# Keys and values of three chains placed by on-chip DMAs, products that begin with the high halves, a longer warm-up, and a new order of calls

## The chip, the cores and the metric

The kernel runs on the 8 cores of one Trainium2 chip. Each core gets 16 of the 128 graphs (1024 rows of 256 numbers) and works alone; nothing is exchanged. The metric is the time of the slowest core, in microseconds (us).

## The reference

One transformer block followed by two graph-attention layers, on 128 graphs of 64 nodes with 256 features:

```python
nx = ln(x, ln1_g, ln1_b)
q, k, v = nx @ wq + bq, nx @ wk + bk, nx @ wv + bv        # 8 heads of 32
scores = q k^T / sqrt(32) + where(adj > 0, 0.1 * adj * adj, -inf)
x1 = x + softmax(scores) v @ wo + bo
x2 = x1 + gelu(ln(x1, ln2_g, ln2_b) @ w1 + b1) @ w2 + b2  # hidden width 1024
for l in range(2):                                         # two graph layers
    q, k = x Wq[l]^T + bq[l], x Wk[l]^T + bk[l]            # width 128
    attn = softmax(where(adj == 0, -1e10, q k^T / sqrt(128)))
    x = ln(x + attn x Wc[l]^T, ln_g[l], ln_b[l])
```

## The kernel before

**Tiles and chains.** The 1024 rows of a core are cut into four chains (`g` = 0 to 3) of 256 rows, that is 4 graphs or 2 tiles of 128 rows. Each chain has two banks of TensorE's accumulator; its 28 jobs (`JOBS`) take them in turn, and a job may begin only when the job two before it has been copied out (`wait_empty`, the semaphores `filled` and `drained`).

**Products in split precision.** Every weight product is made of three products of 128x128 by 128x256 (`product`, L286): an operand is stored as a rounded high half and the rest as a low half, and hi*hi, lo*hi and hi*lo are added. So before a product the data must be copied as high half (ScalarE, ACT) and the rest taken as low half (VectorE, DVE). TensorE waits for both halves (`wait_split`), and then takes, for each chunk of 128 rows of the weight, the three products one after the other. A call such as `a_qk(g, w)` or `m_up(g, k)` is twelve of these; `m_down(g, t)` is twenty-four.

**First layer of a chain.** DVE takes the statistics of the rows (`norm_stats`, `norm_join`), GpSimd (POOL) the reciprocal root and the normalised rows (`normalise`, L904 to L916), TensorE turns them (`a_turn`), ACT scales and rounds (`a_full`, `a_hi`), DVE takes the low half (`a_lo`). Then queries, keys and values (`a_qk`, `a_v`). The keys go into a tile `kT` that holds four heads side by side with zeros between; each head's block is copied by an instruction of its own that covers 32 partitions, two heads on ACT (L661) and two on DVE (L1125), so eight instructions a chain. The values go to `v2` in four instructions of 64 partitions on ACT (L674). Scores, softmax (add, max, shift on DVE, exp on ACT, sum and reciprocal on DVE, scaling on POOL), turned probabilities, values, output product, residual; then the MLP (`m_turn`, `m_up` x4 with `m_gelu`, `m_down` x2), then the graph layers (`l_...`).

**Order.** There is no scheduler: each engine runs a list of calls written out by hand at the end of its block, in order, and waits at semaphores. A late input of one call holds up all that stand behind it on that engine. SyncE (SP) issues the loads in its order; the later weights `w2` and `w_net1` wait until the buffers that they overwrite have been read. TensorE's list begins with 14 warm-up products on the identity, `a_turn(0)`, 6 more, then `fold_bv` (a small product of a bias with the output weight) and `a_turn(1)`, and only then the queries of chain 0. The rows of x and adj are loaded as two rows of 1 KB (x) and eight rows of 256 bytes (adj) for each partition.

## Time and profile before

| | us |
|---|---|
| median of 3 runs | 165.58 (165.18 to 177.24) |
| profiled execution | 165.21 |
| its span, slowest core (core 6) | 163.3 (cores 162.1 to 163.3) |
| TensorE busy | 143.7 (88%) |
| VectorE, ScalarE, GpSimd busy | 101.0, 108.3, 87.6 |
| mean granted clock of TensorE, core 6 | 0.962 |

The span is the stretch from the first to the last instruction of the core; the profiled execution's own time is 1.9 us longer. TensorE's busy time includes overlap: one product is 0.28 us long in the trace, but the next starts 0.12 us after it. So its speed is read from the starts of successive products, and its idle time from the gaps.

### The profile page before, as it was taken

Reading aid. Unit: us, or ns where it says so; the run is one execution under the profiler, and the core shown is the slowest. Engines: PE = TensorE matmul, PEld = TensorE weight load, DVE = VectorE, ACT = ScalarE, POOL = GpSimd, SP = SyncE. Lnnn points to the kernel's source line nnn. Section 1 sums busy time; section 2 is a strip of 40 time slices with the busy share of each in tenths; the row PEclk is TensorE's granted clock in tenths of the full one; section 3 lists DMA queues with packets and bytes.
Section 4 is the critical chain, followed back from the end, with each engine's and each line's share of the span. In section 5 each row is a group of like instructions: output and inputs, shape, how many; then the busy total and the mean of one; then the engine's idle time right before and its main releaser. Section 6 shows DMA issues by size and latency. Waiting matters only on the chain.

```text
span 163.3 us, 3309 instructions; the slowest of 8 cores (162.1 to 163.3 us)
## 1 busy us (share of the span) xinstructions
PE 143.7 (88%) x1212; PEld 131.8 (81%) x1212; DVE 101.0 (62%) x256; ACT 108.3 (66%) x251; POOL 87.6 (54%) x124
## 2 busy tenths in 40 slices
PE   6961999999996996999999999999999999999600
PEld 6951998599774895999999999999999899988300
DVE  0249699699999973853264051123657794786694
ACT  3070769997987899976264356999582679877500
POOL 8737049085968695399959904103305320229961
PEclk9997589999999999999999999999999999999985
DMA  4989352000000016000000000000000000000113
GB/s 117 233 230 325 123 178 86 0 4 6 0 0 4 0 16 245 0 0 4 0 0 4 0 0 0 4 2 0 2 4 0 0 4 0 0 0 4 64 64 128
DMA packets 4303, 7.56 MB, mean 46 GB/s; under 512 B 1472, under 2 KB 3520, under 8 KB 3904
## 3 DMA queue, kind: packets, MB, share of 16 engines
q1 hardware_dynamic: 4288, 7.35, 14.6%
q8 instruction: 10, 0.16, 0.4%
q14 instruction: 5, 0.04, 0.1%
HBM read 6.30 MB, written 1.05 MB: 45 GB/s over the span
## 4 chain that ended last, share of the span: by engine, by line
PE 68%; DVE 15%; ACT 7%; POOL 4%; issue 3%; DVEq 0%; POOLq 0%; ACTq 0%
PE bank L286 50%; PE bank L294 4%; PE bank L467 4%; PE bank L312 4%; DVE kT L1125 2%; POOL scratch L916 2%; PE bank L362 2%; PE bank L449 2%; DVE st L1089 2%; DVE scratch L1138 2%; ACT L703 2%; DVE share L1152 2%; DVE res L1234 1%; ACT scratch L636 1%; DVE top L1142 1%
## 5 line engine op out<-in xcount | busy, mean ns | idle before, releaser
L944 POOL TENSOR_TENSOR hT_lo<-scratch,hT_hi 128x512 fp32r<-128x512 f32 x8 | 10.4, 1296 | 24.3 <-ACT hT_hi L709 24.3
L904 POOL TENSOR_SCALAR rstd<-mv 128x2 f32<-128x2 f32 x16 | 4.1, 258 | 31.4 <-DVE mv L1098 31.0
L286 PE MATMUL bank<-xT_hi,w_hi 128*128 128x256 f32 x64 | 18.7, 292 | 1.3 <-ACT scratch L703 1.3
L703 ACT ACTIVATE scratch<-bank,cols 128x256 f32<-128x256 f32 x32 | 13.4, 471 | 8.1 <-DVE hT_lo L1188 4.1
L286 PE MATMUL bank<-w_hi,hT_hi 128*128 128x256 f32 x64 | 18.6, 291 | 0.0
L286 PE MATMUL bank<-w_lo,hT_hi 128*128 128x256 f32 x64 | 18.1, 283 | 0.0
L286 PE MATMUL bank<-xT_lo,w_hi 128*128 128x256 f32 x64 | 18.1, 283 | 0.0
L286 PE MATMUL bank<-w_hi,hT_lo 128*128 128x256 f32 x64 | 18.1, 283 | 0.0
L286 PE MATMUL bank<-xT_hi,w_lo 128*128 128x256 f32 x64 | 18.1, 283 | 0.0
L1089 DVE BATCH_NORM_STATS2 st<-res 128x6 f32<-128x256 f32 x32 | 11.8, 417 | 4.4 <-DMA res<-x 4.1
L286 PEld LDWEIGHTS bank<-xT_hi,w_hi 128*128 128x128 f32 x64 | 12.2, 191 | 1.8 <-issue 1.7
L1104 DVE TENSOR_TENSOR xT_lo<-bank,xT_hi 128x512 fp32r<-128x512 f32 x12 | 8.2, 682 | 8.3 <-ACT xT_hi L716 6.3
L286 PEld LDWEIGHTS bank<-w_hi,hT_hi 128*128 128x128 f32 x64 | 12.2, 191 | 0.2
L286 PEld LDWEIGHTS bank<-w_hi,hT_lo 128*128 128x128 f32 x64 | 12.3, 192 | 0.0
L286 PEld LDWEIGHTS bank<-xT_hi,w_lo 128*128 128x128 f32 x64 | 12.3, 192 | 0.0
L286 PEld LDWEIGHTS bank<-w_lo,hT_hi 128*128 128x128 f32 x64 | 12.3, 192 | 0.0
L286 PEld LDWEIGHTS bank<-xT_lo,w_hi 128*128 128x128 f32 x64 | 12.2, 191 | 0.0
L908 POOL TENSOR_TENSOR rstd<-rstd,minus_half 128x2 f32<-128x2 f32 x16 | 11.7, 730 | 0.5
L742 ACT ACTIVATE le<-scratch,ltop 64x64 f32<-64x64 f32 x32 | 11.1, 346 | 1.2 <-DVE ltop L1209 0.9
L938 POOL TENSOR_TENSOR scratch<-scratch,share 128x512 f32<-128x512 f32 x8 | 9.1, 1140 | 5.1 <-DVE share L1156 5.1
L636 ACT ACTIVATE scratch<-bank,cols 128x256 f32<-128x256 f32 x8 | 4.1, 558 | 11.7 <-PE bank L294 11.5
L920 POOL TENSOR_TENSOR res<-res,rows 128x512 f32<-128x512 f32 x8 | 10.7, 1337 | 0.1
(117 smaller groups left out, 498.7 us busy)
## 6 DMA issues: line engine op xcount, KB each, us to landing
res<-x SPq DMA_DIRECT2D x4, 256.0 KB, 8.6
raw_a<-w_qkvo SPq DMA_DIRECT2D x2, 512.0 KB, 7.1
raw_b<-w SPq DMA_DIRECT2D x1, 1024.0 KB, 13.5
raw_a<-w SPq DMA_DIRECT2D x1, 1024.0 KB, 6.2
raw_b<-w_net SPq DMA_DIRECT2D x1, 1024.0 KB, 5.6
out<-res SPq DMA_DIRECT2D x8, 128.0 KB, 1.8
rows<-row_vectors SPq DMA_DIRECT2D x1, 768.0 KB, 12.0
scratch<-adj SPq DMA_DIRECT2D x1, 256.0 KB, 11.8
```

The costliest lines, as they stand in the source:

```text
L286: last = mm(dst, lhs(t, a), rhs(t, b), start=(n == 0), stop=(n == len(parts) - 1))
L294: last = nc.tensor.transpose(dst[:, c * ROWS + t * P:c * ROWS + (t + 1) * P], src[:, t, c * P:(c + 1) * P], ident[:])
L312: mm(bank[7][:, 0:P], ident[:], ident[:], start=True, stop=True)
L467: last = mm(dst[:, t * D:(t + 1) * D], lpT[g][:, t], lxw[g][:, t], start=True, stop=True)
L703: last = nc.scalar.activation(hf[g][:, k % 2, at], src[:, at], ACT.Gelu, bias=col["b1"][:, f:f + 1])
L742: last = nc.scalar.activation(le[at, g, t, at], ls[g][at, t], ACT.Exp, bias=ltop[at, g, t:t + 1], accum_out=lshare[at, g, t:t + 1])
L908: nc.gpsimd.tensor_tensor(rstd[:, g], rstd[:, g], minus_half[:], ALU.pow).then_inc(rstd_ready[g], 1)
L920: nc.gpsimd.tensor_tensor(res[:, g], res[:, g], row.rearrange("p (t d) -> p t d", t=1) .to_broadcast([P, TILES, D]), ALU.add).then_inc(don ...
L938: nc.gpsimd.tensor_tensor(e, e, spread(share[:, g, t]), ALU.mult).then_inc(p_ready[g], 1)
L944: nc.gpsimd.tensor_tensor(h[1], hf[g][:, k % 2], h[0].bitcast(F32), ALU.subtract)\
L1089: last = nc.vector.bn_stats(st[:, g, t], res[:, g, t])
L1104: tt(dst, src, hi.bitcast(F32), ALU.subtract).then_inc(is_drained(g, job), 1)
```

## The change

Six things, all in one edit:

1. The loads: x and adj are laid out by the host so that each partition reads one piece of 2 KB. x of chain 2 is loaded ahead of adj.
2. Keys of chains 1 to 3: ACT copies them with two instructions over 128 partitions into a flat buffer (`k_flat`), and SP issues four DMAs that place the heads in `kT`. Values of chains 1 to 3: one ACT copy into `v_flat` (the space of `le`), then four DMAs. Chain 0 is copied as before. The wait of every move stands on SP's queue, in the order shown below. The values' columns are reordered (head index innermost), so that the weight load of `a_values` reads every fourth number of `v2`.
3. Products take hi*hi and hi*w_lo for all chunks first and the products with the late low half at the end; TensorE waits for the high half first, and for the low half only between the two parts.
4. Warm-up: 17 products before `a_turn(0)` and 8 behind it; then the queries and keys of chain 0 come first, and `a_turn(1)` and `fold_bv` behind them.
5. The split of wq, wk, wv, wo is done weight by weight, wq first; the normalised rows of chains 0 and 1 are made on DVE (`a_hat`) and not on POOL.
6. New order of calls on all engines.

```diff
+            def move_k(g):
+                sp.wait_ge(zeroed[g % 2], DC + 1)
+                if g >= 2:
+                    wait_filled(sp, g - 2, "a_s1")
+                wait_drained(sp, g, "a_k")
+                for j in range(QUADS):
+                    at = slice(j * HD, (j + 1) * HD)
+                    sp.dma_start(kT[at, g % 2, :, j, :], k_flat[g][at]).then_inc(k_moved[g], 16)
+            def move_v(g):
+                ...
+                wait_drained(sp, g, "a_v")
+                for b in range(2):
+                    for a in range(2):
+                        ...
+                        sp.dma_start(dst[:, :, b, a, :], src[:, :, a, :]).then_inc(v_moved[g], 16)
+            load_x(0); load_columns(); load_qk(); load_x(1); load_vo()   # written one a line
+            load_x(2); load_adj(); load_x(3); load_1(); load_rows()
+            move_k(1); load_2(); move_v(1); move_k(2); move_k(3); move_v(3); move_v(2); load_l()
```

```diff
-            def product(dst, lhs, rhs, terms):
-                parts = [(t, a, b) for t in terms for a, b in ((0, 0), (1, 0), (0, 1))]
-                for n, (t, a, b) in enumerate(parts):
-                    last = mm(dst, lhs(t, a), rhs(t, b), start=(n == 0), stop=(n == len(parts) - 1))
+            def product(dst, lhs, rhs, terms, x_first, lo_wait=None):
+                known = ((0, 0), (0, 1)) if x_first else ((0, 0), (1, 0))
+                late = (1, 0) if x_first else (0, 1)
+                for n, t in enumerate(terms):
+                    for a, b in known:
+                        mm(dst, lhs(t, a), rhs(t, b), start=(n == 0 and b + a == 0), stop=False)
+                if lo_wait:
+                    lo_wait()
+                for n, t in enumerate(terms):
+                    last = mm(dst, lhs(t, late[0]), rhs(t, late[1]), start=False, stop=(n == len(terms) - 1))
```

```diff
 a_values
-                wait_drained(pe, g, "a_v")
+                if g in V_MOVED:
+                    pe.wait_ge(v_moved[g], 16 * 4)
+                else:
+                    wait_drained(pe, g, "a_v")
-                                      v2[:, g % 2, 2 * t + b, j].rearrange("p a d -> p (a d)"),
+                                      v2[:, g % 2, 2 * t + b].rearrange("p a (d j) -> p j (a d)", j=H // 2)[:, j],
```

```diff
 ACT: keys of chains 1 to 3 (a_v_flat: one copy of 128x512)
+            def a_k_flat(g):
+                src = wait_filled(act, g, "a_k")
+                ...
+                for c in range(DC):
+                    last = nc.scalar.activation(k_flat[g][:, c], src[:, c * ROWS:(c + 1) * ROWS], ACT.Identity,
+                                                bias=col["bk"][:, c:c + 1])
 DVE: normalised rows of chains 0 and 1
+            def a_hat(g):
+                dve.wait_ge(rstd_ready[g], 2)
+                for t in range(TILES):
+                    ts(x_hat[g][:, t], res[:, g, t], mv[:, g, t, 0:1], rstd[:, g, t:t + 1], ALU.subtract, ALU.mult)\
+                        .then_inc(hat_ready[g], 1)
 POOL
             def zero_le():
+                for g in V_MOVED[-2:]:
+                    pool.wait_ge(v_moved[g], 16 * 4)
```

The first part of the new lists, with calls on one line separated by commas:

```text
TensorE: warm_up(17), a_turn(0), warm_up(8), a_qk(0,0), a_qk(0,1), a_turn(1), fold_bv, a_v(0), a_qk(1,0),
  a_qk(1,1), a_scores(0,0), a_turn(2), a_scores(0,1), a_v(1), a_turn(3), a_qk(2,0), a_scores(1,0), a_qk(2,1),
  a_scores(1,1), a_turn_p(0,0), a_turn_p(0,1), a_v(2), a_values(0), a_scores(2,0), a_out(0), a_qk(3,0),
  a_turn_p(1,0), a_turn_p(1,1), a_qk(3,1), a_values(1), a_scores(2,1), m_turn(0), a_out(1), a_v(3),
  a_scores(3,0), m_up(0,0), m_up(0,1), m_up(0,2), m_turn(1), a_scores(3,1), m_up(0,3), a_turn_p(2,0), m_up(1,0), ...
ScalarE: split_w(0), a_full(0), a_hi(0), split_w(1), split_w(2), split_w(3), a_q(0), a_full(1), a_hi(1), a_k(0),
  a_v(0), a_q(1), a_k_flat(1), a_full(2), a_hi(2), ...; later m_gelu(0,0), a_exp(2,1), m_gelu(0,1), m_hi(1),
  m_gelu(0,2), m_gelu(1,0), m_gelu(1,1), a_copy_p(2,0), a_copy_p(2,1), m_gelu(0,3), a_hi_o(2), split_l(0),
  split_l(1), a_exp(3,0), m_gelu(1,2), m_gelu(1,3), ..., a_exp(3,1), ..., m_gelu(2,0), ...
VectorE: zero_k(0,0), a_norm(0), norm_join(0), a_hat(0), zero_k(0,1), split_w(0), a_norm(1), norm_join(1),
  a_lo(0), split_w(1), scale_biases, a_norm(2), a_hat(1), split_w(2), norm_join(2), edge_terms(0),
  edge_terms(1), split_w(3), edge_terms(2), a_lo(1), a_k(0), a_norm(3), ...
GpSimd: zero_v(0), zero_k(1,0), zero_k(1,1), zero_v(1), a_root(0), a_root(1), a_normalise(2), a_normalise(3), ...
```

At the end of the lists the two graph layers take chain 1 ahead of chain 0; the last calls (`l_scores(3,1)` and what follows) keep their order on TensorE and ScalarE.

## Rows read from the trace of the kernel before

**Rows 1.** The page, part 1: busy time of each engine.
```profile
PE 143.7 (88%) x1212; PEld 131.8 (81%) x1212; DVE 101.0 (62%) x256; ACT 108.3 (66%) x251; POOL 87.6 (54%) x124
```

**Rows 2.** Stretches: length, busy (x) of PE, PEld, DVE, ACT, POOL, clock, DMA share, GB/s.
```profile
17.00:21.00 4.00, 4.00 (x21) 4.00 (x20) 2.49 (x6) 2.92 (x6) 0.00 (x0) 0.50 0.19 75
...
16.40:50.60 34.20, 34.16 (x302) 29.15 (x301) 30.37 (x69) 28.95 (x62) 19.49 (x26) 0.93 0.14 47
50.60:64.80 14.20, 11.23 (x114) 9.61 (x110) 11.16 (x25) 13.32 (x23) 11.06 (x16) 1.00 0.22 75
64.80:126.20 61.40, 61.40 (x540) 60.38 (x541) 26.09 (x66) 40.40 (x93) 30.85 (x35) 1.00 0.01 1
150.50:163.30 12.80, 2.89 (x12) 1.57 (x11) 8.90 (x25) 2.56 (x11) 7.53 (x13) 0.78 0.24 82
```

**Rows 3.** Timeline, first 23 us: start, duration, instruction, idle before with its releaser.
```profile
1.55 6.25 PE L312 MATMUL bank<-ident 128*128 128x128 f32 x28 [1.55 <-POOL ident L874]
4.11 0.75 DVE L1089 BATCH_NORM_STATS2 st<-res 128x6 f32<-128x256 f32 x2 [4.11 <-DMA res<-x]
...
7.84 0.66 PE L294 MATMUL bank<-ident,scratch 128*128 128x128 f32 x4
...
8.33 1.50 PE L312 MATMUL bank<-ident 128*128 128x128 f32 x12
...
10.32 0.69 DVE L1109 TENSOR_TENSOR xT_lo<-scratch,xT_hi 128x512 fp32r<-128x512 f32 x1 [5.17 <-ACT xT_hi L626]
...
11.10 1.10 PE L319 MATMUL bank<-raw_a,cols 128*128 128x256 f32 x4 [1.26 <-DMA raw_a<-w_qkvo]
...
14.16 1.23 DVE L1064 TENSOR_TENSOR w_qkvo_lo<-raw_a,w_qkvo_hi 128x1024 fp32r<-128x1024 f32 x1
...
15.70 1.12 PE L294 MATMUL bank<-ident,scratch 128*128 128x128 f32 x4 [3.50 <-POOL scratch L916]
...
17.04 0.41 PE L286 MATMUL bank<-xT_lo,w_qkvo_hi 128*128 128x256 f32 x1
...
17.26 0.41 PE L286 MATMUL bank<-xT_hi,w_qkvo_hi 128*128 128x256 f32 x1
...
22.71 0.28 PE L286 MATMUL bank<-xT_hi,w_qkvo_lo 128*128 128x256 f32 x1
...
22.83 0.28 PE L286 MATMUL bank<-xT_lo,w_qkvo_hi 128*128 128x256 f32 x1
```

**Rows 4.** Timeline: a residual, an `a_values`, and the ends of TensorE's longest gaps.
```profile
47.70 0.69 DVE L1167 TENSOR_TENSOR res<-bank,res 128x512 f32<-128x512 f32 x1
...
49.60 1.15 PE L386 MATMUL bank<-scratch,v 128*64 128x64 f32 x32
...
52.17 0.66 PE L294 MATMUL bank<-ident,scratch 128*128 128x128 f32 x4 [1.42 <-POOL scratch L916]
...
64.78 0.36 PE L286 MATMUL bank<-xT_hi,w_hi 128*128 128x256 f32 x1 [1.32 <-ACT scratch L703]
```

**Rows 5.** The page, part 6: DMAs, KB each, median us from issue to landing.
```profile
raw_a<-w SPq DMA_DIRECT2D x1, 1024.0 KB, 6.2
...
out<-res SPq DMA_DIRECT2D x8, 128.0 KB, 1.8
...
scratch<-adj SPq DMA_DIRECT2D x1, 256.0 KB, 11.8
```

**Rows 6.** The tile `res` on SP's queue from 3.5 to 4.0 us: the load of chain 2.
```profile
L259 SPq DMA_DIRECT2D res<-x x1: 1644/1644/1644, 3.7 to 3.7; - x1
...
DMA to landing us min/median/max: 12.0/12.0/12.0
```

**Rows 7.** Groups by line and operation: count, busy us, mean ns, idle before.
```profile
L1125 DVE TENSOR_SCALAR kT<-bank,cols 32x256 f32<-32x256 f32 x16 | 7.8, 487 | 0.3
...
L661 ACT ACTIVATE kT<-bank,cols 32x256 f32<-32x256 f32 x16 | 7.4, 464 | 1.6 <-PE bank L286 1.4
...
L703 ACT ACT_TABLE_LOAD x3 | 3.8, 1283 | 0.1
```

674 lines of the change are left out of this document (364 added, 310 removed).

## The prediction

> **What bounds the kernel now.** First the page: TensorE is busy 143.7 of 163.3 us, no other engine over 108.3 [rows 1]. Then where it is not busy, by stretches [rows 2]: from 64.8 to 126.2 us without any gap, from 16.4 to 50.6 us nearly so, but in 50.6 to 64.8 us it is busy only 11.2 of 14.2, and after 150.5 us it has 12 instructions left: the last two chains' statistics and stores, a tail of 12.8 us. So time can come from three places: the first 16.4 us, the 14 us behind 50.6, the tail. Whatever shortens another engine's work elsewhere is hidden by TensorE.
>
> The timeline of the start [rows 3] shows the rest. 14 warm-up products take 6.25 us, `a_turn(0)` comes at 7.84, but the turn of chain 1, which stands ahead of the first queries, at 15.70, after 3.50 us of idleness. Besides, the engine then runs slowly: in the products' starts, 17.04 and 17.26 are 0.21 us apart, 22.71 and 22.83 0.12. The granted clock there is 0.50 [rows 2], 1.2 of 2.4 GHz: it had fallen over the sparse stretch from 9.8 to 15.7 us, in which only `fold_bv` ran. First product at 16.46.
>
> **The start, step by step.** Warm-up: 14 products end at 7.8; by then the clock is full, so three more (six instructions, half of the twelve in 1.50 us [rows 3]) take 0.7 us: `a_turn(0)` at 8.5. Its rows are ready by then: x lands at 4.11, and DVE makes them in 0.7 to 1.1 us (bounds: one DVE instruction over both tiles 0.69 us; two of POOL's, 1.1 us); I take 1.0, hidden by the warm-up. From the turn to `a_lo` the trace shows 10.32 - 7.84 = 2.48 us, so the high half is ready at 11.0. The eight further products run from 9.0 to 11.0 and bridge just that. ACT's split of wq comes first in its list; the weights that `fold_bv` waits for land at 11.1, wq and wk before, and DVE has 2 us for wq's low half. First product at 11.0: **5.5 us earlier**, and at full clock. The first 22 products no longer cost 0.21 but 0.12 us each, 2.0 us, the turn 0.3 us: **2.3 us**.
>
> Given back: `a_turn(1)` (0.65) and `fold_bv` (0.95) now lie between products, 1.6 us in place of none. Low halves: the four high products of `a_qk(0,0)` last 0.5 us, the low half takes DVE 0.7: 0.2. `a_hat(1)` on DVE stands behind `a_lo(0)`, `split_w(1)` and `a_norm(2)`, so it ends at 14.3, 0.3 after `a_qk(0,1)`. `a_lo(1)` ends near 18.0, 0.25 after the high products that wait for it. Together 2.35 us. Net **-5.5 us**: the keys of chain 1 are done at 20.5 where before they and `a_v(0)` were at 26.
>
> This rests on `a_norm(2)`, which waits for x of chain 2. Before it landed 3.7 + 12.0 = 15.7 us [rows 6], behind adj, which took 11.8 us for 256 KB [rows 5] at 256 bytes a piece. Now adj comes later, in pieces of 2 KB. The loads up to wv and wo, 1.56 MB, had landed at 11.1 [rows 3]; at the rate of `w2`, 1 MB in 6.2 us [rows 5], x of chain 2, now next in line, takes 1.5 more: 12.6, just when DVE comes to it.
>
> **The stretch behind 50.6.** `m_turn(0)` waited 1.42 us for POOL's normalised rows [rows 4]. From chain 0's residual at 47.70 to it are 4.5 us. TensorE had 3.2 us of work to cover them (two turned probabilities, a score, values); the new list adds `a_qk(3,0)` and `a_qk(3,1)`, 24 x 0.12 = 2.9: covered, -1.5. A further 0.5 us of small gaps around it goes too. The gap before 64.78 is two table loads of 1.28 us [rows 7] between the GELU of `m_h0` and that of `m_h1`, as an exponential stands between them; TensorE lacks an empty bank. In the new list `a_exp(2,1)` stands in the same place, so I leave 1.0 of its 1.45 us. Net **-2.5 us**.
>
> **K and V.** DVE loses 3 x 4 x 0.487 = 5.8 us, ACT's eight instructions a chain become four-and-two: 3 x (1.86 - 0.93) = 2.8 us for the keys [rows 7], and the values' four become one. Both are 85 to 95% busy from 16.4 to 50.6 us [rows 2], and with TensorE 5.5 us ahead they must be earlier by as much: this makes the first gain hold, it adds none. Each move is four DMAs on SP: issue 0.4 us each, and landing as for a store of 128 KB, 1.8 [rows 5]: 3.5 us from `k_flat` to `kT`. Worked through the lists, the slack is 5.1, 4.0 and 4.7 us for the keys of chains 1, 2, 3 (for instance `k_flat(1)` at 21.3, `a_scores(1,0)` at 26.4). Queued behind SP's waits: `load_2` (behind `move_k(1)`, at 23; lands 6.2 later [rows 5], needed at 43), `load_l` (at 50, needed at 64). On POOL `zero_le` waits for moves long done. All this at zero; if the cover is gone, it is the fourth rival.
>
> **High halves first.** It saves a wait only where TensorE waits for a low half, and from 64.8 on it waits for nothing: zero beyond the above.
>
> **Late part and tail.** ACT's table loads go from 6 to 10: 5.1 us, beside 40.4 of 61.4 us of busy time [rows 2], so hidden on average. The last calls are the same; tail zero (bounds -0.6, a DVE operation beside POOL's long ones, to +0.7, `l_total(3,1)` ahead of `l_residual(2,1)`). For in-order waits that I don't see I add 0.6.
>
> Sum: -5.5 - 2.5 + 0.6 = **-7.4**, against the profiled execution's 165.2: **157.8 us**. That execution is 0.4 below the median of the runs, 165.58, less than I can resolve.
>
> **Rivals.**
>
> *The second chain starts late* (9%). If x of chain 2 lands as late as before, `a_hat(1)` ends at 15.7 + 0.75 + 1.0 = 17.5, the turn is 3.2 us later, and TensorE stands idle as it did ahead of the cold stretch, whose price was 2.3. Against it: adj is behind. Up to 163.3, middling 162.
>
> *The middle gives it back* (22%). ACT switches between GELU and exponentials ten times; each pair of loads, 2.6 us, can hold up a bank, and four are new. For it: the gap before 64.78 is just this. Against: no other pair did so. With half of the 5.1 us plus the whole 1.45 us gap: +3.1, 161 us.
>
> *The strided weight load* (6%). Every fourth number of `v2` is read. No row shows such a read; with the contiguous one an `a_values` takes 1.15 us [rows 4]. Bounds: no cost, or all four calls twice as long, 4.6 us; no gain is to be had, as the same numbers are read. I take zero, as the nearest row has 32 products in that time, each with a load beside it. At the other end 162.4.
> The Trainium skill, SBUF — State Buffer, section "Door 1: The DMA port swizzle (why [64,N] ≈ [32,N])", says full bandwidth needs at least two consecutive accesses in one line of 16 bytes; a step of 16 bytes never has that. By it this load is the slow one. No run here shows it yet.
>
> *The moves come late: slower than before* (5%). `a_scores` of chains 1, 2, 3 stand in TensorE's line, each with all behind it. With L from flat copy to landing the stall is 3L - 13.8. It eats the gain at L = 7.1 us and makes the kernel slower by 2% from L = 8.2. For it: four landings of 1.8 one after the other plus issue make 8.9, and adj took 11.8 in a full queue; then 3 x 8.9 - 13.8 = 12.9, 170.7 us. Against it: several loads overlapped before, and the queue is empty after 21 us.
> The Trainium skill, SBUF — State Buffer, section "The DMA setup-cost knee (why "@ 1 MiB" ≠ asymptote)", gives each transfer a fixed cost of about 2 us; as an estimate from it, four in series would be 8 us, and 168 for the kernel, four overlapped nothing.
>
> *Everything is covered* (8%). TensorE saturated from 11.0 to the tail: 154.5 to 155.5 us.
>
> **How the numbers follow.** Forecast 50%, its own range 155.6 to 160.2. What a measurement can tell from no change is 2% of 165.6, that is 162.3 to 168.9. Faster: 50 + 8 + 6 of the first rival, 18 of the second, 3 of the third: 85. Slower: 4, same: 11. The range of 154.8 to 162.2 leaves out the slow side of three rivals and the edge of the last, 2 in 10.
>
> **What would show it.** First weight product near 11.0 and a granted clock of 1 from then on: start right. Turn of chain 1 near 14.3, x of chain 2 landed by 12.5. No wait on `k_moved` at the scores; if there, by how much L exceeds 4 to 5 us. `m_turn(0)` without idleness, and how long `m_up(0,3)` waits for ACT. An `a_values` of 1.15 us or longer. The prediction is wrong if gaps of over 3 us together stand between 60 and 126 us where now there are none.

## The result, and the profile after

The changed kernel takes **163.07 us** (median of 4 executions, 161.77 to 164.01) against 165.43 for the kernel before, measured beside it. The ratio is 0.986, with a 95% interval of 0.983 to 0.989: 1.4% faster, where 4.7% was forecast, and less than the 2% that the forecast counted as a change. The profiled execution took 162.69 us and its slowest core spans 160.9 us, 2.4 us less than in the execution of before that the sum was made against. The time lies above the forecast's range (154.8 to 162.2). Here and below the ratios leave out slow executions (the cores of one die over 1% longer than the other's at a lower clock, or the time over 1.5% above the kernel's fastest), while the medians in us hold them.

The page of the changed kernel, part 1, then two lines of part 4 and two of part 6:

```profile
PE 144.8 (90%) x1222; PEld 134.3 (83%) x1222; DVE 99.9 (62%) x249; ACT 107.1 (67%) x241; POOL 86.3 (54%) x116
...
PE 79%; ACT 8%; DMA 5%; DVE 3%; issue 2%; SPq 0%; DVEq 0%
PE bank L348 38%; PE bank L352 19%; PE bank L463 5%; DMA raw_a<-w_qkvo 5%; PE bank L436 4%; PE bank L360 4%; PE bank L551 4%; PE bank L447 2%; ACT le L844 2%; PE bank L533 1%; PE bank L542 1%; ACT scratch L808 1%; DVE res L1345 1%; ACT scratch L851 1%; DVE res L1352 1%
...
raw_a<-w_qkvo SPq DMA_DIRECT2D x2, 512.0 KB, 8.9
...
kT<-scratch SPq DMA_DIRECT2D x12, 64.0 KB, 2.1
```

TensorE got *more* busy time, 144.8 against 143.7 us [rows 1], though the slow-clock stretch is gone and ten short instructions are all that was added. Something in its list became longer. L463 is the line of `a_values`, with 5% of the chain.

**The start** came nearly as forecast on most cores. Timeline of the changed kernel, core 2 (the slowest one), 8 to 16 us:

```profile
8.23 0.60 PE L360 MATMUL bank<-ident,scratch 128*128 128x128 f32 x4
8.66 1.95 PE L379 MATMUL bank<-ident 128*128 128x128 f32 x16
9.86 0.63 ACT L684 ACTIVATE w_qkvo_hi<-raw_a 128x512 fp32r<-128x512 f32 x1 [7.64 <-DMA raw_a<-w_qkvo]
11.44 0.63 ACT L710 ACTIVATE xT_hi<-scratch 128x512 fp32r<-128x512 f32 x1
12.21 0.35 PE L348 MATMUL bank<-xT_hi,w_qkvo_hi 128*128 128x256 f32 x1 [1.59 <-ACT xT_hi L710]
15.34 0.60 PE L360 MATMUL bank<-ident,scratch 128*128 128x128 f32 x4
```

`a_turn(0)` at 8.23 (forecast 8.5). The first weight product comes at 12.21 on this core, and at 9.6 to 12.2 over the eight, median 10.7 (forecast 11.0). Two things spread them. One is the row with the 7.64: ACT's first call is `split_w(0)`, and it waits for the 512 KB of wq and wk, which landed between 6.6 and 9.8 us. On core 2 it was 9.8, so `a_full(0)` behind it waited too. The other is `a_turn(0)` itself, at 6.9 to 8.3, as the granted clock rose to 1.0 between 4.5 and 7.5 us during the warm-up. On every core the first product starts 2.35 us behind the start of the split or 2.5 behind the turn, whichever comes later. On core 2 `a_turn(1)` follows the products of `a_qk(0,1)` without idleness; on core 7, the earliest, it waited 1.0 us for its rows. From 8 to 150 us the granted clock reads 1.0 on all eight cores.

**The longer instructions.** The first `a_values` of the changed kernel in the timeline of core 2, and all 128 of its products and weight loads by their source line (min, median, max in ns, first and last start in us):

```profile
35.57 2.13 PE L463 MATMUL bank<-scratch,v 128*64 128x64 f32 x32
...
L463 PEld LDWEIGHTS bank<-scratch,v x128: 192/216/218, 35.6 to 95.5; 128*64 128x64 f32 x128
L463 PE MATMUL bank<-scratch,v x128: 281/283/332, 35.6 to 95.6; 128*64 128x64 f32 x128
```

The group of 32 lasts 2.13 us where it lasted 1.15 [rows 4]. From the first to the last start it is 1.85 against 0.93, on every core: the pitch went from 0.030 to 0.060 us. Four calls: **3.7 us**.

**The wait for moved keys.** SP's queue and the first row of `a_scores(1,0)` in the timeline of core 2, then the DMAs into `kT` from 22 to 27 us (to landing: min, median, max):

```profile
22.77 2.68 SPq L298 DMA_DIRECT2D kT<-scratch  x4
25.55 0.53 SPq L283 DMA_DIRECT2D raw_a<-w  x1
...
29.46 1.08 PE L436 MATMUL bank<-kT,scratch 128*64 128x256 f32 x8 [2.21 <-issue]
...
DMA to landing us min/median/max: 2.0/2.1/4.5
```

The flat copy was done at 22.7. Four issues take 2.68 us, not 1.6, and the last piece, issued at 24.9, lands after 4.5 us, not 1.8. So L, from the flat copy to the landing, was 6.7 us here. `a_scores(1,0)` waited 2.2 us by the record, 2.5 by the starts of the products. Over the cores that last piece lands 2.0 to 4.5 us after its issue and the gap is 0 to 2.5 us; five cores have another of 0.6 to 1.4 us at `a_scores(2,0)`.

**Behind 50.6 us.** The gap of `m_turn(0)` is gone. The one of `m_up(0,3)` grew: on every core its first product starts 1.83 us behind the one before it, where it was 1.6. ACT and TensorE of core 2:

```profile
54.73 1.28 ACT L785 ACT_TABLE_LOAD   x1
56.02 0.63 ACT L785 ACTIVATE scratch<-scratch 128x512 f32<-128x512 f32 x1
56.67 1.28 ACT L808 ACT_TABLE_LOAD   x1
57.97 0.84 ACT L808 ACTIVATE scratch<-bank,cols 128x256 f32<-128x256 f32 x2
...
58.95 0.35 PE L348 MATMUL bank<-xT_hi,w_hi 128*128 128x256 f32 x1 [1.45 <-ACT scratch L808]
```

From there to 148 us TensorE has no gap.

**The tail** is 0.8 us shorter: from the start of the last product to the end of the span 7.9 us, where before 8.7 (over the cores 7.9 to 8.2 against 8.2 to 8.9). DVE's rows, before (core 6) and after (core 2):

```profile
154.40 2.26 DVE L1234 SCALAR_TENSOR_TENSOR res<-res,mv,rows 128x256 f32<-128x256 f32 x2
156.58 0.86 DVE L1222 SCALAR_TENSOR_TENSOR res<-bank,lshare,res 128x256 f32<-128x256 f32 x2
...
153.42 0.87 DVE L1333 SCALAR_TENSOR_TENSOR res<-bank,lshare,res 128x256 f32<-128x256 f32 x2
...
155.00 0.86 DVE L1345 SCALAR_TENSOR_TENSOR res<-res,mv,rows 128x256 f32<-128x256 f32 x2
```

In the old list `l_centre(2,1)` (L1234) stood ahead of `l_residual(3,1)` (L1222), which waits for the last product: the residual started 2.0 us behind the start of that product (154.60). In the new list the residual stands first and starts 0.4 us behind it (153.00), and the centring, later, takes 0.9 and not 2.3 us.

**The ledger.** From the first product to the last, before (core 6): 154.60 - 16.47 = 138.1 us; after (core 2): 153.00 - 12.21 = 140.8. So 4.3 us were won ahead of the first product, 2.7 lost behind it and 0.8 won in the tail: together the 2.4 us of the span. Of terms I can name, the middle gained 2.3 (clock, as forecast) + 1.65 + 1.6 (old gaps) + 0.5 (one at 128 us) = 6.05, and paid 1.6 (turn and fold) + 3.7 (`a_values`) + 2.5 (`k_moved`) + 1.8 (table loads) = 9.6. That is 3.6 us lost, against 2.7 seen; the 0.9 gained beside them I do not place.

### The profile page after: what moved, and what is told of

It reads as the page before. It is cut to its first block, busy times and chain, and to the rows that moved or that the text cites. A ratio compares the mean times of both kernels' runs of the same rounds, so it can differ in the third digit from the quotient of the medians.

```text
span 160.9 us, 3323 instructions; the slowest of 8 cores (157.7 to 160.9 us)
## 1 busy us (share of the span) xinstructions
PE 144.8 (90%) x1222; PEld 134.3 (83%) x1222; DVE 99.9 (62%) x249; ACT 107.1 (67%) x241; POOL 86.3 (54%) x116
## 4 chain that ended last, share of the span: by engine, by line
PE 79%; ACT 8%; DMA 5%; DVE 3%; issue 2%; SPq 0%; DVEq 0%
PE bank L348 38%; PE bank L352 19%; PE bank L463 5%; DMA raw_a<-w_qkvo 5%; PE bank L436 4%; PE bank L360 4%; PE bank L551 4%; PE bank L447 2%; ACT le L844 2%; PE bank L533 1%; PE bank L542 1%; ACT scratch L808 1%; DVE res L1345 1%; ACT scratch L851 1%; DVE res L1352 1%
## 5 line engine op out<-in xcount | busy, mean ns | idle before, releaser
L348 PE MATMUL bank<-xT_hi,w_hi 128*128 128x256 f32 x64 | 17.3, 292 | 1.4 <-ACT scratch L808 1.4
L348 PE MATMUL bank<-xT_hi,w_lo 128*128 128x256 f32 x64 | 16.7, 283 | 0.0
L348 PE MATMUL bank<-w_hi,hT_hi 128*128 128x256 f32 x64 | 16.0, 288 | 0.0
L808 ACT ACTIVATE scratch<-bank,cols 128x256 f32<-128x256 f32 x32 | 13.4, 471 | 3.8 <-PE bank L352 3.7
L348 PE MATMUL bank<-w_lo,hT_hi 128*128 128x256 f32 x64 | 15.7, 283 | 0.0
L348 PEld LDWEIGHTS bank<-xT_hi,w_hi 128*128 128x128 f32 x64 | 12.2, 191 | 2.4 <-issue 2.3
L1302 DVE TENSOR_TENSOR hT_lo<-scratch,hT_hi 128x512 fp32r<-128x512 f32 x8 | 8.7, 1092 | 7.5 <-ACT hT_hi L814 7.5
L844 ACT ACTIVATE le<-scratch,ltop 64x64 f32<-64x64 f32 x32 | 11.1, 346 | 3.3 <-DVE ltop L1320 3.0
L352 PE MATMUL bank<-xT_lo,w_hi 128*128 128x256 f32 x64 | 12.9, 283 | 0.0
L1013 POOL TENSOR_TENSOR rstd<-rstd,minus_half 128x2 f32<-128x2 f32 x16 | 12.1, 758 | 0.7
L348 PEld LDWEIGHTS bank<-w_hi,hT_hi 128*128 128x128 f32 x64 | 12.2, 191 | 0.1
L1025 POOL TENSOR_TENSOR res<-res,rows 128x512 f32<-128x512 f32 x8 | 11.1, 1386 | 2.4 <-DVE rows L1165 2.3
L348 PEld LDWEIGHTS bank<-w_lo,hT_hi 128*128 128x128 f32 x64 | 12.2, 191 | 0.0
L348 PEld LDWEIGHTS bank<-xT_hi,w_lo 128*128 128x128 f32 x64 | 12.2, 191 | 0.0
L825 ACT ACTIVATE scratch<-bank,cols 128x256 f32<-128x256 f32 x16 | 6.6, 470 | 7.0 <-PE bank L352 6.9
L436 PE MATMUL bank<-kT,scratch 128*64 128x256 f32 x64 | 8.6, 389 | 2.2 <-issue 2.2
L814 ACT ACTIVATE hT_hi<-scratch 128x512 fp32r<-128x512 f32 x16 | 10.1, 632 | 0.5
```

What stands on the lines that cost most here:

```text
L348: mm(dst, lhs(t, a), rhs(t, b), start=(n == 0 and b + a == 0), stop=False)
L352: last = mm(dst, lhs(t, late[0]), rhs(t, late[1]), start=False, stop=(n == len(terms) - 1))
L436: last = mm(dst[b * NODES:(b + 1) * NODES, c * 256:(c + 1) * 256], qT[g][:, c, n * NODES:(n + 1) * NODES], kT[:, g % 2, c, :, n * NODES:(n ...
L808: last = nc.scalar.activation(hf[g][:, k % 2, at], src[:, at], ACT.Gelu, bias=col["b1"][:, f:f + 1])
L814: nc.scalar.activation(hT[0][:, g % 2, 2 * k:2 * k + 2].rearrange("p f r -> p (f r)"), hf[g][:, k % 2], ACT.Identity).then_inc(gelu_done[g ...
L844: last = nc.scalar.activation(le[at, g, t, at], ls[g][at, t], ACT.Exp, bias=ltop[at, g, t:t + 1], accum_out=lshare[at, g, t:t + 1])
```

## Experiments

Ratios are to the kernel before, each measured beside the kernel. Ten of the kernels start from the step of 8 bytes of experiment 2, called "step 2" below. For each, first the edit.

**1 and 2. Values laid out for another step.** In the change, the 64 numbers that one weight load reads lie 16 bytes apart (four numbers). Here one after the other (4 bytes, moved in pieces of 128 bytes) and two apart (8 bytes, 256-byte pieces).

```diff
-        v2 = sb("v2", [P, 2, GRAPHS, 2, H // 2 * HD])
+        v2 = sb("v2", [P, 2, 2, TILES * H // 2 // s, 2, s * HD])          # s = 1, 2
-                      v2[:, g % 2, 2 * t + b].rearrange("p a (d j) -> p j (a d)", j=H // 2)[:, j],
+                      v2[:, g % 2, b, t * (H // 2 // s) + j // s].rearrange("p a (d j) -> p j (a d)", j=s)[:, j % s],
```

> The changed kernel with the values laid out so that the weight load of a_values reads neighbouring numbers, as the kernel before did; the moves of the values then copy pieces of 128 bytes (8 for each source partition and DMA) in place of 512. Theory (the strided read doubles a_values, 1.85 us in place of 0.93 from first to last start, four times): a_values back to 0.93, kernel 3.7 us faster than the changed one, about 159.4, ratio to the kernel before 0.964. Rival (the longer a_values was filled time, the products behind it wait for something else anyway): a_values 0.93, but the kernel gains under 1 us. Second rival: small pieces make the moves of the values late, and a_values(1) waits for them.

> The same with every second number read (a step of 8 bytes, two numbers of a line of 16 bytes) and pieces of 256 bytes. If two reads for each line of 16 bytes are enough, a_values is 0.93 and the kernel as with step 1, about 159.4, ratio 0.964; if any step other than 1 halves the rate, a_values stays at 1.85 and the kernel at 163, ratio 0.986.

Step 1: **160.74 us**, ratio 0.972 (0.966 to 0.978). Step 2: **160.37**, 0.970 (0.968 to 0.972). `a_values` takes 0.93 and 0.96 us from first to last start. The row of step 2, core 2, that answers to the 216 ns above:

```profile
L463 PEld LDWEIGHTS bank<-scratch,v x128: 135/138/143, 31.3 to 89.6; 128*64 128x64 f32 x128
```

So 2.3 to 2.7 of the 3.7 us came back, and the small pieces of step 1 cost nothing that shows. Of the rest, part turned into waits for the keys of chains 2 and 3, to which TensorE now comes earlier. Core 7 of step 2:

```profile
28.62 0.84 ACT L756 ACTIVATE scratch<-bank,cols 128x256 f32<-128x256 f32 x2 [0.50 <-PE bank L352]
...
29.55 3.70 SPq L298 DMA_DIRECT2D kT<-scratch  x4
...
34.76 1.08 PE L436 MATMUL bank<-kT,scratch 128*64 128x256 f32 x8 [1.60 <-ACT le L780]
```

The keys of chain 2 are copied at 29.46, the four issues last until 33.25, and `a_scores(2,0)` starts 5.3 us behind the copy. The releaser that the record names had long been done; it was the last landing.

The clock took another part. On core 0 of step 2 the wait at `a_scores(2,0)` was 2.1 us, and its granted clock read 0.5 from 35.5 to 38.9 us; on core 3 the first product waited 2.2 us, as its weights landed late, and the clock read 0.5 from 11.7 to 15.1. These two are the slowest cores (158.0 and 157.7 us; the others 154.9 to 156.4). More on this behind experiment 13.

**3. Kernel before with only the strided read.**

```diff
-        v2 = sb("v2", [P, 2, GRAPHS, H // 2, 2, HD])
+        v2 = sb("v2", [P, 2, GRAPHS, 2, H // 2 * HD])
-                      v2[:, g % 2, 2 * t + b, j].rearrange("p a d -> p (a d)"),
+                      v2[:, g % 2, 2 * t + b].rearrange("p a (d j) -> p j (a d)", j=H // 2)[:, j],
```

> The kernel before with one part of the change alone: the values' columns with the head index innermost, so that the weight load of a_values reads every fourth number. Theory: a_values 1.85 in place of 0.93, and as TensorE bounds the kernel but for two gaps, 2.5 to 3.7 us slower than the kernel before, ratio 1.015 to 1.022 (the first of the four lies ahead of work that waits for POOL until 52.17 and may be hidden). Rival: the doubling belongs to something else in the changed kernel (the DMAs that run beside it); a_values stays 0.93 and the ratio 1.00.

**168.9 us**, ratio 1.024 (1.022 to 1.026): 3.9 us slower, with nothing else changed. Core 6:

```profile
L386 PEld LDWEIGHTS bank<-scratch,v x128: 192/216/219, 41.4 to 71.0; 128*64 128x64 f32 x128
```

The same 216 ns in the other kernel. The cost is the step's, in both.

**4. High halves first, undone** in the changed kernel: `product` in its old order, with the wait for the low half ahead of all of it.

```diff
-                for n, t in enumerate(terms):
-                    for a, b in known: ...
-                if lo_wait: lo_wait()
+                if lo_wait: lo_wait()
+                parts = [(t, a, b) for t in terms for a, b in ((0, 0), (1, 0), (0, 1))]
```

> The changed kernel with the products in the old order (for each chunk hi*hi, lo*hi, hi*lo) and TensorE waiting for the low half ahead of the first of them; all calls in the new order. Theory (beyond the start TensorE waits for no low half, so the new order of products is worth 0.2 to 0.5 us at a_qk(0,0), a_qk(1,0) and a few turns): 0.3 to 1.5 us slower than the changed kernel, ratio 0.988 to 0.995. Rival (the new list of calls leaves so little between the turn and its product that the low half is late at nearly every stage): slower by 3 us or more, ratio 1.00 or above.

**169.5 us**, ratio 1.026 (1.020 to 1.032), 6.4 us slower than the changed kernel: the largest single effect of all the runs. TensorE's waits in it (line waited for: us in total, times, longest):

```profile
PE bank L348 <- DVE xT_lo L1237: 3.2, 3, 2.6
PE bank L348 <- POOL hT_lo L1048: 1.1, 2, 0.9
PE bank L348 <- DVE hT_lo L1298: 0.9, 1, 0.9
PE bank L348 <- DVE xT_lo L1201: 0.8, 2, 0.7
```

None of these four stands among the waits of the changed kernel. They add to 6.0 us on this core, the slowest, and to 4.3 to 5.5 on the others; the 2.6 stands at the first product, where TensorE of the changed kernel waits up to 1.6 for the high half, and behind it this core's clock read 0.5 for 3.4 us, which no other core had. The `hT_lo` ones stand at `m_down`, between 68 and 121 us, where the forecast had said that TensorE waits for nothing.

**5. High halves first alone**, put into the kernel before.

```diff
+            # product, rows_product, a_qk, a_out, m_up, m_down, l_qk as in the changed kernel; lists, loads, layouts as before
```

> The kernel before with one part of the change alone: the new order of the three products and the wait for the low half between them; lists, loads and copies as before. The changed kernel lost 6.6 us when this part was undone, with new waits of 0.4 to 1.2 us ahead of products in eight places. Theory (this part and the new lists belong together: the old lists leave TensorE with other work wherever a low half is made, so that it waits for none): ratio 0.997 to 1.000, under 0.5 us. Rival (the order of products is worth 4 us by itself, the lists little): ratio 0.975.

**164.66 us**, ratio 0.997 (0.996 to 0.998): 0.5 us. So the same edit is worth 0.5 us in the old lists and 6.4 in the new. The reading is that in the old lists the cover for each low half was there already, and that the new lists leave it out and count on the new order.

**6 and 7. No moves.** All four chains' keys and values are evicted head by head to their places, as before, at the step of the change and at step 2.

```diff
-K_MOVED, V_MOVED = (1, 2, 3), (1, 2, 3)
+K_MOVED, V_MOVED = (), ()
-            move_k(1) ... move_v(2)                       # SP
-            a_k_flat(1), a_v_flat(1), ...                 # ACT
+            a_k(1), a_v(1), ...                           # ACT, and a_k(1), a_k(2), a_k(3) on DVE
```

> The changed kernel with keys and values of all four chains copied straight by ACT and DVE as before, no DMA moves, all else the same (DVE's key copies put in behind norm_join(3), a_shift(1,0) and ahead of a_lo_o(1)). Theory (the moves cost waits of 0.5 to 3.6 us on TensorE at the scores, different on each core, but relieve DVE of 5.8 and ACT of 5.6 us in a stretch where both are 85 to 95 percent busy): slower than the changed kernel by 1 to 4 us, 164 to 167, though the waits at a_scores(1,0) go. Rival (the relief was never needed, the waits are the only effect): faster by 1 to 2.5 us, 160.5 to 162.

> The changed kernel with the values laid out for a step of 8 bytes and no moves: keys and values of all four chains are evicted head by head straight to their places, by ACT and DVE, as in the kernel before. It says what the moves are worth when the weight load costs nothing. From the pair with the step of 16 bytes (165.07 without moves, 163.07 with them) the moves are worth 2.0 us; the step gave 2.7 us with moves. If the two add, this kernel takes 162.4 us against 160.4 with moves. Rival (with a_values shorter, the engines that evict are the later ones, so that without moves the step gives back nearly all it wins): 164 or more. Rival the other way (the moves' own waits are what limits once a_values is short): 160.5 or less, and then the moves are worth nothing.

**165.07 us** (ratio 0.997, 0.994 to 1.000), and at step 2 **162.67** (0.985, 0.983 to 0.987). The moves are worth 2.0 us at the one step and 2.3 at the other (1.8 and 2.4 by the ratios). The step without moves is worth 2.4, with moves 2.7 (2.0 and 2.6): within the noise the two add. Waits of TensorE in the second, core 4:

```profile
PE bank L342 <- ACT scratch L802: 1.6, 1, 1.6
...
PE bank L346 <- DVE xT_lo L1199: 1.1, 1, 1.1
...
PE bank L342 <- ACT xT_hi L704: 1.0, 1, 1.0
```

The first of the three is the bank behind the table loads, as in the changed kernel. The others: without moves ACT and DVE are late with the halves. The gaps of this stretch (1.0, 0.9, 0.6, 1.3 and 1.4 us between 24 and 38 us) are the same on all eight cores to 0.05 us; those of the moves differ from core to core by 2 us. Still the spans differ: on cores 1, 2 and 4 the granted clock read 0.5 from 39.0 to 42.4 us, behind these gaps, and they span 160.6 to 160.8 us, the five others 158.8 to 159.3.

**8 and 9. The load of w2 behind the moves.** First only behind `move_k(2)`, then also waiting until its keys have landed.

```diff
             move_k(1)
-            load_2()
             move_v(1)
             move_k(2)
+            sp.wait_ge(k_moved[2], 16 * QUADS)            # second kernel only
+            load_2()
```

> The step-2 kernel with the load of w2 (1 MB) issued behind move_k(2) in place of between move_k(1) and move_v(1). In the step-2 profile the keys' moves of chain 1 land up to 4.5 us after their issue and those of chain 2 take 3.8 us to issue and 2 to 3 to land, and TensorE waits 0.6 to 1.4 us at a_scores(1,0) and 1.0 to 2.4 at a_scores(2,0). Theory (the big load fills the queue that the moves stand in): both waits under 0.5 us, kernel 1.5 to 2.5 us faster, ratio 0.957. Rival (the waits come from the issue of 12 small DMAs, 0.6 to 1 us each, with the values' four ahead of chain 2's keys): waits as before, ratio 0.970. Should w2 now be late for ACT's split_2 at 46 us, a new wait shows there.

> The step-2 kernel with the load of w2 behind move_k(2), and SP waiting for that move's landing ahead of the load. With the load behind move_k(2) and no wait, the last of those four DMAs landed 4.7 us after its issue on one core (2.0 to 2.9 where it was least), as the last of move_k(1) did in the changed kernel, where the load followed that. Theory (a big load issued right behind a move holds up the move's last piece): all moves of keys land 2.0 to 2.3 us after issue on all cores, the wait at a_scores(2,0) is 0.7 to 1.1 us everywhere and not up to 3.4, the spread of the cores' spans shrinks under 1.5 us; slowest core 1 us faster than with step 2, ratio 0.963. Rival (the spread comes from the other cores' traffic): waits spread as before, ratio 0.970.

**159.92 us** (0.967, 0.962 to 0.971) and **159.62** (0.962, 0.959 to 0.965). The theory was that the load, right behind a move, holds up the move's last piece. The second has the lowest median of all runs, but only 0.8 us below step 2, and two of the signs expected of it did not come: the landings are not all 2.0 to 2.3 us, and the cores' spans differ by 4.1 us, not under 1.5. The pieces of keys to their landing: experiment 9, core 2, chain 1 (21 to 25 us); experiment 9, core 0, chain 2 (29 to 33 us), where SP waits for the landing and issues nothing behind; experiment 4, core 2, chain 1 (22 to 27 us), where the load of `w2` is issued 0.7 us behind the last piece:

```profile
DMA to landing us min/median/max: 2.0/2.1/2.9
...
DMA to landing us min/median/max: 2.0/2.0/3.9
...
DMA to landing us min/median/max: 2.0/2.1/2.1
```

So the last piece can be late with nothing behind it, and on time with the load behind it. In experiment 9 it lands 2.0 to 3.1 us after its issue in chain 1 and 2.0 to 3.9 in chain 2; with the load right behind, 2.0 to 4.5 in the changed kernel, 2.1 to 3.4 in step 2, and 2.0 on all eight cores of experiment 4. The longest of all, 4.5 and 4.7 (one core of experiment 8), had the load behind them, so it may add to a late landing, but what makes the last piece late is not shown, nor where the 0.8 us come from. What is shown is the other side: the moves of chain 1's values, issued right behind the load, land after 3.9 to 6.7 us in the changed kernel and 2.1 to 3.2 in experiment 9; `a_values(1)` did not wait for them. `a_scores(2,0)` still waits 0.9 to 2.6 us: in chain 2 it is 4.2 to 5.9 us from the first issue to the last landing.

**10. Two queues.** From experiment 9; pieces 2 and 3 of each chain's keys are issued by ACT, right behind its flat copy.

```diff
-                for j in range(QUADS):                     # SP, move_k
+                for j in range(QUADS // 2):
+                wait_drained(act, g, "a_k")                # ACT, end of a_k_flat
+                for j in range(QUADS // 2, QUADS):
+                    nc.scalar.dma_start(kT[at, g % 2, :, j, :], k_flat[g][at]).then_inc(k_moved[g], 16)
```

> The kernel of the experiment in which the load of w2 waits for the moves of chain 2, but pieces 2 and 3 of each chain's keys are issued by ACT right behind its flat copy, pieces 0 and 1 by SP. Theory (what makes the wait for k_moved long is that four issues of 0.6 to 0.7 us stand one behind the other on SP before the last landing of 2.0): L falls from 4.7 to about 3.3 us, the gap at a_scores(2,0) from 0.9 to 2.6 us on the cores to 0 to 1.2, the one at a_scores(3,0) goes, and the kernel takes 158.3 to 158.9 us against 159.6. Rival (the landings themselves are serial, or two queues share what limits them): each landing grows to 3 us or more, the gaps stay, 159.6. Second rival, slower: ACT, which holds the line to a_hi and a_exp behind the flat copy, pays 1.3 us for two issues per chain and its next calls are late by as much: a new gap of about 1 us at a_turn_p or a_out, 160.5.

**159.65 us** (0.967, 0.963 to 0.971): no different from experiment 9. But the trace is another. Rows of core 2:

```profile
30.04 2.25 SPq L298 DMA_DIRECT2D kT<-scratch  x2
30.06 1.25 ACTq L766 DMA_DIRECT2D kT<-scratch  x2
...
34.73 1.08 PE L437 MATMUL bank<-kT,scratch 128*64 128x256 f32 x8 [0.85 <-issue]
...
42.18 1.59 ACTq L766 DMA_DIRECT2D kT<-scratch  x2
43.82 0.60 ACT L802 ACTIVATE xT_hi<-bank 128x512 fp32r<-128x512 f32 x1 [1.75 <-issue]
44.52 0.35 PE L349 MATMUL bank<-w_qkvo_hi,xT_hi 128*128 128x256 f32 x1 [0.76 <-issue]
```

The wait at `a_scores(2,0)` goes on seven of the eight cores, and core 2, shown, keeps 0.85 us of it; the one at `a_scores(3,0)` goes on all. From the first issue to the last landing it is 3.0 us in chain 2 (4.6 on core 2), where experiment 9 had 4.2 to 5.9. Of that fall 1.3 us are the issues; the rest is the last landing, 2.3 us here on those seven cores. Ahead of `a_out(0)`, which follows, 0.35 us of waiting are new. In exchange ACT spends 1.6 us issuing just ahead of `a_hi_o(1)`, and `a_out(1)` starts 0.8 to 1.6 us late. The theory was right on the wait and the second rival on the price; together, no gain that shows.

**11, 12 and 13. Scores one product later**: from step 2, from experiment 9, and from experiment 10.

```diff
             a_qk(2, 0)
-            a_scores(1, 0)
             a_qk(2, 1)
+            a_scores(1, 0)
...
-            a_scores(2, 0)
             a_out(0)
+            a_scores(2, 0)
...
-            a_scores(3, 0)
             m_up(0, 0)
+            a_scores(3, 0)
```

> The step-2 kernel with three calls of TensorE's list moved behind their neighbour: a_scores(1,0) behind a_qk(2,1), a_scores(2,0) behind a_out(0), a_scores(3,0) behind m_up(0,0). Each then stands 1.45 us later. Theory (a move takes 4.7 us from the flat copy to its landing, 2.6 of issue and 2.0 to land, and the list leaves 3.6 to 4.2): the three waits of 0.6 to 1.4, 1.0 to 2.4 and 0 to 1.4 us fall under 1 us each and 2 us or more in all are won, ratio 0.955 to 0.960. Rival (the softmax of these chains is then late and the wait returns at the turned probabilities or at the GELU): ratio 0.968 to 0.972.

> The kernel in which the load of w2 waits for the moves of chain 2, with a_scores(1,0), (2,0), (3,0) one product later each; all moves on SP. If the gap of 2.1 us at 32 us in the kernel with the scores later alone was the load of w2 falling into the moves, it falls to under 1 us and the kernel takes 158.5 us; if it is the exponentials, which now start later, the gap stays at 2.1 us on every core and the kernel takes 159.6 to 160.2.

> The two-queue kernel with, besides, a_scores(1,0), (2,0) and (3,0) one product of TensorE's list later each. If the moves' waits are all that stands at these places, both edits together remove them, and the kernel takes 157.5 to 158.2 us, with the 1.8 us behind the table loads left as the only gap over 0.5 us. Rival: scores later make the exponentials later, and the gap comes back ahead of a_turn_p, as in the kernel with the scores later alone, where 2.1 us stood at 32 us and 1.2 at 35 us on every core: then no faster than the two-queue kernel, 158.5 to 160.

**160.5** (0.972, 0.968 to 0.976), **160.57** (0.975, 0.971 to 0.979) and **159.9 us** (0.966, 0.963 to 0.969): no gain in any, and the second is slower than experiment 9, from which it starts (0.962, 0.959 to 0.965). The waits on keys go, but in the first two 2.1 us stand ahead of `a_out(0)` on every core. Core 0 of the first:

```profile
31.38 1.77 DVE L1262 TENSOR_TENSOR scratch<-scratch,top 128x512 f32<-128x512 f32 x1
...
33.19 0.63 ACT L785 ACTIVATE scratch<-scratch 128x512 f32<-128x512 f32 x1 [0.97 <-DVE scratch L1262]
33.72 0.58 ACT L794 ACTIVATE xT_hi<-bank 128x512 fp32r<-128x512 f32 x1
...
34.40 0.36 PE L348 MATMUL bank<-w_qkvo_hi,xT_hi 128*128 128x256 f32 x1 [1.88 <-issue]
```

Chain 1's scores came later, so their shift on DVE did, so the exponential on ACT did; and behind that exponential, in ACT's order, stands `a_hi_o(0)`, for which `a_out(0)` waits. Besides, `a_scores(2,0)` had been the work that covered this hand-over. With two queues the gaps are 0.65 and 1.44 in place of 2.1 and 1.2.

The clock is the rest of the price. The length of the stretch, busy time and count of PE, PEld, DVE, ACT, POOL, clock, DMA share and GB/s, for core 0 and then core 6 of the first:

```profile
31.00:36.90 5.90, 3.05 (x47) 2.61 (x46) 5.87 (x8) 2.81 (x6) 3.72 (x3) 1.00 0.25 56
37.00:40.40 3.40, 3.40 (x16) 2.04 (x15) 2.67 (x8) 0.00 (x0) 2.25 (x5) 0.50 0.00 0
...
31.00:36.90 5.90, 3.05 (x47) 2.60 (x46) 5.90 (x8) 3.15 (x6) 3.39 (x3) 1.00 0.30 64
37.00:40.40 3.40, 3.40 (x29) 2.74 (x28) 2.84 (x10) 0.00 (x0) 2.38 (x5) 1.00 0.00 0
```

The same gaps, 3.05 busy of 5.9 us on both. Then core 0 ran 16 products at the lower of the two levels (1.2 GHz, where 1.00 is 2.4), core 6 29 in the same time; from first to last product they take 138.5 and 137.0 us. In this kernel six of eight cores have such a stretch near 37 us, in experiment 12 seven, four of them of 6.8 us; step 2 has one there, experiment 9 two, and the changed kernel and experiments 10 and 13 none in their profiled executions. Eleven of the variants of the changed kernel have such a stretch ahead of 50 us in their profile, and in all eleven the slowest core is one of those with it. So a gap of 2 us near 33 us costs some cores about 1.5 us more. Which cores, the waits alone do not tell.

**14. wq and wk in two DMAs**, from step 2.

```diff
-                sp.dma_start(raw_a[:, 0:qk], wqkvo[:, 0:qk]).then_inc(qk_loaded, 16)
+                sp.dma_start(raw_a[:, 0:qk // 2], wqkvo[:, 0:qk // 2]).then_inc(q_loaded, 16)
+                sp.dma_start(raw_a[:, qk // 2:qk], wqkvo[:, qk // 2:qk]).then_inc(qk_loaded, 16)
```

> The step-2 kernel with wq (256 KB) and wk loaded by two DMAs in place of one of 512 KB, so that ACT may split wq as soon as it is there. Theory (the slowest core begins its first product when wq and wk have landed, between 7.4 and 10 us by core, the others at 9.6 to 11 after the warm-up): first product of the slowest core 10.7 in place of 11.6 to 12.2, all others as they are; kernel 0.5 to 1 us faster than with step 2, ratio 0.965. Rival (DMAs in flight share the 16 engines, so the smaller load lands no earlier): no change, 0.970.

**161.21 us** (0.976, 0.971 to 0.982): not faster. The latest first product of the cores comes at 10.9 in place of 11.6, but then `a_turn(1)` waits 0.8 to 1.6 us on four cores, as x of chain 2, behind all these loads, lands no earlier (11.2 to 13.0, where 11.1 to 12.1 in step 2).

**15. The exponential behind the GELU**, from step 2: ACT's `a_exp(2,1)` behind `m_gelu(0,1)` and `m_hi(1)`, and DVE's `m_lo(1)` ahead of `a_sum(2,1)`.

```diff
             m_gelu(0, 0)
-            a_exp(2, 1)
             m_gelu(0, 1)
             m_hi(1)
+            a_exp(2, 1)
```

> The step-2 kernel with a_exp(2,1) moved on ACT behind m_gelu(0,1) and m_hi(1) in place of ahead of them, and on DVE m_lo(1) ahead of a_sum(2,1). Theory (m_up(0,3) waits 1.48 us for the bank that m_gelu(0,1) empties, which stands behind an exponential and two table loads of 1.28 us): the gap of 1.83 us near 54 us falls under 0.4, kernel 1 to 1.5 us faster, ratio 0.963. Rival (the wait moves on to m_up(1,2) or to the turned probabilities of chain 2): gap gone there and back within 10 us, ratio 0.970.

**161.37 us** (0.977, 0.974 to 0.980): 1.0 us slower. The 1.83 us are gone; 1.25 us (the turned probabilities), 0.83 (`m_up(1,2)`) and 0.56 (`m_down`) take their place. Core 1:

```profile
60.72 0.66 PE L447 MATMUL bank<-ident,scratch 128*128 128x128 f32 x4 [0.97 <-POOL scratch L1046]
```

**16. No bridge**: step 2 without the eight warm-up products behind `a_turn(0)`.

```diff
             a_turn(0)
-            warm_up(8)
```

> The step-2 kernel without the eight warm-up products behind a_turn(0). TensorE is then idle from 8.9 to 10.3 or 12 us. Theory A (the clock falls over this gap, as it did before over the sparse stretch from 9.8 to 15.7 us): granted clock 0.5 for some microseconds of products, each 0.21 in place of 0.12 us, 2 to 3 us lost, ratio 0.985. Theory B (the gap is too short against the rest of the work around it, and the first product waits for weights and not for the bridge): clock 1.0, ratio 0.970, first product as before or 0.3 us earlier on the cores whose weights land early.

**162.23 us** (0.975, 0.972 to 0.977), against 0.970 (0.968 to 0.972) with them. The intervals just meet, so a cost of some half a per cent is likely, not certain. Stretches of core 6 (length; busy time and count of PE, PEld, DVE, ACT, POOL; clock, DMA share, GB/s):

```profile
4.80:11.50 6.70, 4.20 (x35) 3.86 (x35) 4.62 (x13) 3.31 (x7) 2.49 (x5) 1.00 0.99 281
11.60:14.90 3.30, 3.30 (x18) 3.30 (x17) 3.29 (x11) 1.27 (x3) 1.18 (x4) 0.50 0.96 318
15.00:29.00 14.00, 13.83 (x109) 11.72 (x108) 11.86 (x27) 12.52 (x27) 7.40 (x13) 1.00 0.43 110
```

TensorE idled near 9 to 10 us, and its clock then fell to the lower level; 18 products run in 3.3 us where 27 would. That happened on three cores near 11.5 us, where TensorE had idled 2.8 to 3.2 us; on the five others it had idled 2.2 to 2.6. A fourth core has such a stretch near 37, behind its wait for keys, which the bridge does not touch. In the profiled execution of step 2, with the bridge, one core (3) has it near 12 us. So the bridge does not exclude it; that it makes it rarer rests on one profile each.

## Why the prediction missed

**The strided weight load at zero: wrong, mis-sized by 3.7 us.** This is the step that took the time out of the range. The bounds were right ("no cost, or all four calls twice as long, 4.6 us") and the truth lay near the upper one: 0.93 us more per call, 3.7 in all, 3.9 in the kernel before. The nearest row that I went by, 32 products in 1.15 us "each with a load beside it", speaks for the opposite: experiment 3 changes only the layout of the values, and with it the step of the load, and the pitch of these 64-column products doubles with it, so the load sets the pitch and a slower one has no cover. And the rival with a rule behind it got 6%.
By the rule of the Trainium skill, SBUF — State Buffer, section "Door 1: The DMA port swizzle (why [64,N] ≈ [32,N])", full rate wants two consecutive accesses in one 16-byte line. The traces agree on this read: steps of 4 and 8 bytes load in 138 ns, 16 bytes in 216.

**K and V moves at zero: wrong by 0 to 2.5 us per core.** The slacks were roughly right (read back from the waits 4.6, 4.6 and 5.5 us for chains 1, 2, 3, forecast 5.1, 4.0 and 4.7), L was not. Issue is 0.6 to 0.74 us for most pieces, not 0.4, 2.7 together in chain 1 and up to 3.6 in the others, not 1.6. The last landing is 2.0 at best, near the 1.8 of the forecast, but up to 4.5. So L was 4.2 to 6.7 us for chain 1 and 3.9 to 5.7 for the others, not 3.5. Why the last landing differs so much stays open (experiment 9). The landings did overlap, so the far end of that rival (8.9 us) was wrong too. In the sum the moves are a gain: experiments 6 and 7 give 2.0 to 2.3 us, where the forecast gave them none beyond holding the start's.
The Trainium skill, SBUF — State Buffer, section "The DMA setup-cost knee (why "@ 1 MiB" ≠ asymptote)", has about 2 us fixed for a transfer; the best pieces here agree, with 2.0, and the late ones, up to 4.5, lie above it.

**The stretch behind 50.6: -2.5 forecast.** `m_turn(0)` without idleness and the small gaps gone: right. The gap at the table loads was 1.6 from start to start and counted as 1.45; 1.0 of it was to stay, and it is 1.83, or 1.7 counted the same way: the same two loads as before. Wrong by 0.7. Experiment 15 shows that the exponential cannot simply be moved away.

**High halves first at zero: wrong as to why.** Against the kernel before the forecast needs no term, but the reason given ("from 64.8 on it waits for nothing") was read from lists that are replaced. In the new ones the order saves 4.3 to 6.0 us of waits by core, 2.0 of them behind 60 us. That the forecast came out unharmed is luck: the new lists and the new order came together.

**The start: right in the middle of the cores, not at their edge.** Median 10.7 against 11.0, clock full, x of chain 2 in time (landed at 11.7 to 12.9, forecast 12.6), keys of chain 1 done at 19.7 to 20.4 on seven cores and 21.1 on core 2, against 20.5. But the time is that of the slowest core, and the cores' first products spread by 2.6 us where before by 0.8. The mean span over the cores fell by 3.6 us, the slowest by 2.4. Both spreads make up these 1.2 us: core 2, at 160.9, started its products late (12.2) and waited 2.2 us for keys; core 6, at 160.6, started at 10.8, as forecast, and waited 2.3 us for keys in three places.

**Late part at zero: right.** Ten table loads, and no gap over 0.5 us between 60 and 148 us on core 2. **Tail at zero: wrong by 0.8,** in the kernel's favour. The forecast took the last calls to be the same; on DVE `l_centre(2,1)` has moved behind `l_residual(3,1)`. It had named a DVE operation beside POOL's long ones as a bound of -0.6, and this is what came.

The sum with the measured terms: 157.8 + 3.7 (step) + 0.7 (table loads) - 0.8 (tail), less the 0.6 of allowance, is 160.8, against 162.7 for the profiled execution. The waits for keys and the late first product of the slowest core (2.2 and 1.2 us) lie over these 1.9 by 1.5, of which 0.6 is that core's shorter way from the first product to the keys of chain 1 (8.9 us, forecast 9.5); the rest I do not place. Two rivals that I held apart, the strided load (6%) and the moves (5%), came true together, the second in part, without making the kernel slower. Of the middle that gives it back (22%, 3.1 us) 0.7 came.

**What beats both kernels.** Experiments 9 and 10, 159.6 us, 3.8 and 3.3% under the kernel before by their ratios and 2.1% by their medians under the changed one: step of 8 bytes, `w2` loaded when the keys of chain 2 have landed. Step 2, without the later load, is already at 3.0%. Taking out single waits beyond that (experiments 10 to 13, 15) brought each time a wait of another engine of the same size, and in some a slower clock behind it.

## What to carry over

When an edit changes how an operand is read, ask first whether the engine that reads it is what sets the pitch of that group: short products leave their weight load bare, and a bound of "twice as long" is then the value to take, not a far end with a small chance. Cost a small transfer on the critical path by all its issues plus the last landing, and take the landing of the worst core, not of the best. Where a time is that of the slowest core, compare the cores' clocks as well as their waits. A zero that is read from the old order of calls holds only for the old order.
